# Causal attention: two key blocks' exponentials multiplied in full 32-bit, and a cast written as a two-input step

### Which function is being tuned?

```python
def _L1_attn_ref(x, Wq, Wk, Wv):
    ...
    q = _apply_rope(x @ Wq, cq, sq)
    k = _apply_rope(x @ Wk, ck, sk)
    v = x @ Wv
    q = q.reshape(b, t, ng, npg, h)
    k = k.reshape(b, t, ng, h)
    v = v.reshape(b, t, ng, h)
    att = jnp.einsum('bigph,bjgh->bgpij', q, k) / h ** 0.5
    causal = jnp.tril(jnp.ones((t, t), dtype=bool))
    att = jnp.where(causal, att, -jnp.inf)
    att = jax.nn.softmax(att, axis=-1)
    out = jnp.einsum('bgpij,bjgh->bgpih', att, v)
    return jnp.transpose(out, (0, 2, 1, 3, 4)).reshape(b, t, c)
```

### Which lines change?

In the causal attention the blocks 4 and 6 get neither a high half nor a rest: TensorE multiplies the 32-bit exponentials with 32-bit values in one product for each half of 512 columns that the block reaches. GpSimd copies the 32-bit values of these two blocks for each head into a new buffer, whose other columns VectorE fills once. In the split of the maxima (windowed and causal attention) VectorE's cast of the second part to bf16 becomes rest * 0 + rest, a step with two inputs and the same result.

```diff
--- before.py
+++ after.py
@@ -58,7 +58,8 @@
 SLOTS = 4
 
 REST_FULL = "vpvpvpvp"
-REST_CAUSAL = "vpvpvpvp"
+REST_CAUSAL = "vpvpnpnp"
+DIRECT = tuple(t for t, who in enumerate(REST_CAUSAL) if who == "n")
 BIG = 3.0e38
 TWO_ONES = float(np.array([0x3F803F80], np.uint32).view(np.float32)[0])
 OUTSIDE = -1.0e30
@@ -108,7 +109,7 @@
         g["slots"] = 2 * SLOTS if mode == "window" else SLOTS
 
         g["late"], g["turn"] = mode == "full", {"window": 1, "full": 0, "causal": 6}[mode]
-        g["fills"] = 3 if mode == "window" else 2
+        g["fills"] = {"window": 3, "full": 2, "causal": 4}[mode]
         before["calls"] += calls
         before["init"] += calls * g["fills"]
         before["stores"] += calls * (B // 2) * g["stores"]
@@ -831,6 +832,8 @@
                 r["vb"] = take([SLOTS, g["nt"], Z_ROWS], BF16)
                 r["vr"] = vr_all
                 r["vt"] = take([g["nt"], HD])
+                if g["mode"] == "causal":
+                    r["vf"] = take([SLOTS, len(DIRECT), Z_ROWS])
                 r["p"] = [take([T]) for _ in range(4)]
                 r["high"] = [x.bitcast(BF16)[:, 1:2 * T:2] for x in r["p"]]
                 r["rest"] = [r_work[:, x * T:(x + 1) * T] for x in range(4)]
@@ -842,7 +845,7 @@
             return r
 
         AB = {m: attn_buffers(GEO[m]) for m in GEO}
-        AT_NAMES = ["init", "init_k", "vpad", "vchain", "mx", "red", "neg", "mt", "split", "sc", "exp", "rest_v", "rest_p",
+        AT_NAMES = ["init", "init_k", "vpad", "vchain", "vf", "mx", "red", "neg", "mt", "split", "sc", "exp", "rest_v", "rest_p",
                     "pv", "oev", "chain"]
         AT_DMA = ["load0", "load1", "load2", "load3", "row0", "row1", "row2", "row3", "z0", "z1"]
 
@@ -1013,6 +1016,9 @@
                 link(2, pool.tensor_tensor(R["vt"], v, vb[:, :, 0:HD], ALU.subtract))
                 link(3, pool.tensor_copy(vb[:, :, HD:2 * HD], R["vt"]))
                 link(4, pool.tensor_tensor(vb[:, :, 2 * HD:3 * HD], R["vt"], vb[:, :, HD:2 * HD], ALU.subtract))
+                if g["mode"] == "causal":
+                    for x, t in enumerate(DIRECT):
+                        pool.tensor_copy(R["vf"][:, j % 4, x, 0:HD], v[:, t, :]).then_inc(S["vf"], 1)
                 link(5, pool.tensor_copy(vr[:, :, 0:HD], vb[:, :, 0:HD]))
                 pool.tensor_copy(vr[:, :, HD:2 * HD], R["vt"]).then_inc(S["vpad"], 1)
 
@@ -1138,6 +1144,14 @@
                     return
                 lo = t * P if g["mode"] == "causal" else 0
                 halves = [(half, max(lo, half * CH), (half + 1) * CH) for half in range(2) if lo < (half + 1) * CH]
+                if g["rest"][t] == "n":
+                    if t == DIRECT[0]:
+                        pe.wait_ge(S["vf"], at((g["slots"] * i + j + 1) * len(DIRECT)))
+                    for half, c0, c1 in halves:
+                        last = pe.matmul(bank[0:Z_ROWS, 6 + half, c0 - half * CH:CH], R["vf"][:, j % 4, DIRECT.index(t), :],
+                                         R["p"][t % 4][:, c0:c1], start=False, stop=True, skip_group_check=True)
+                    last.then_inc(S["pv"], 1)
+                    return
                 for half, c0, c1 in halves:
                     pe.matmul(bank[0:Z_ROWS, 6 + half, c0 - half * CH:CH], R["vb"][:, j % 4, t, :],
                               R["high"][t % 4][:, c0:c1], start=(t == 0), stop=(g["mode"] == "causal"),
@@ -1275,7 +1289,8 @@
                 v.scalar_tensor_tensor(out=rest, in0=mt, scalar=-1.0, in1=part[0], op0=ALU.mult,
                                        op1=ALU.subtract).then_inc(S["red"], 1)
                 v.wait_ge(S["red"], at(reduced(i, j) + NS))
-                v.tensor_copy(part[1], rest).then_inc(S["chain"], 1)
+                v.scalar_tensor_tensor(out=part[1], in0=rest, scalar=0.0, in1=rest, op0=ALU.mult, op1=ALU.add
+                                       ).then_inc(S["chain"], 1)
                 v.wait_ge(S["chain"], at(3 * u + 2))
                 v.tensor_tensor(part[2], rest, part[1], ALU.subtract).then_inc(S["chain"], 1)
                 v.wait_ge(S["chain"], at(3 * u + 3))
@@ -1303,6 +1318,8 @@
                 fills += [(R["vf"][:, :, :, HD:3 * HD], 0.0), (R["vf"][:, :, :, 3 * HD:], 1.0)]
             else:
                 fills += [(R["vb"][:, :, :, 3 * HD:], 1.0)]
+                if g["mode"] == "causal":
+                    fills += [(R["vf"][:, :, :, HD:3 * HD], 0.0), (R["vf"][:, :, :, 3 * HD:], 1.0)]
             assert len(fills) == g["fills"]
             for tile, value in fills:
                 v.memset(tile, value).then_inc(S["init_k"], 1)
```

### What does the profiler show before the change?

The page is one execution under the profiler, slowest core; times in us unless marked ns, Lnnn a source line. Parts: engine busy times, 40 slices in busy tenths (PEclk is TensorE's granted clock), DMA queues, the critical chain, the costliest instruction groups (busy, mean ns, idle before and its releaser), DMA issues.

```text
span 2942.1 us, 46938 instructions
## 1 busy us (share of the span) xinstructions
PE 2148.7 (73%) x11683; PEld 1240.1 (42%) x11683; DVE 1930.1 (66%) x3880; ACT 1137.5 (39%) x1904; POOL 1247.7 (42%) x1378
## 2 busy tenths in 40 slices
PE   2559957489787799999995269553899996346763
PEld 1347724367544233333331269531344442336662
DVE  3844454645536688888886424367899996786662
ACT  1324533244533155555553034321344444124441
POOL 5310020300202288888885563434455554553134
PEclk9879978799888699999996589766899999566565
DMA  3554310744303511121114233224122223312232
GB/s 84 207 140 114 80 59 12 272 113 115 99 0 127 182 40 40 40 49 40 40 38 139 81 99 98 64 85 171 35 59 55 54 59 77 101 49 83 80 90 72
DMA packets 225859, 253.31 MB, mean 86 GB/s; under 512 B 33255, under 2 KB 159240, under 8 KB 225228
## 3 DMA queue, kind: packets, MB, share of 16 engines
q1 hardware_dynamic: 216492, 232.68, 27.2%
q0 software_dynamic: 9216, 18.89, 2.4%
HBM read 128.31 MB, written 122.32 MB: 85 GB/s over the span
## 4 chain that ended last, share of the span: by engine, by line
PE 39%; DVE 18%; issue 12%; SPq 9%; POOL 8%; DMA 6%; ACT 3%; DVEq 1%; POOLq 1%; ACTq 1%; PEldq 0%
PE bank L1148 6%; PE bank L1078 6%; PE bank L1142 5%; PE bank L1114 4%; SPq L937 4%; PE bank L1842 3%; DVE work L1253 2%; DMA work<-rows_scr 2%; DVE work L459 2%; POOL rows_scr L1700 2%; PE bank L1441 2%; POOL work L651 2%; PE bank L1448 2%; POOL work L1709 2%; DVE work L434 2%
## 5 line engine op out<-in xcount | busy, mean ns | idle before, releaser
L1206 ACT ACTIVATE work<-bank 128x1024 f32<-128x1024 f32 (+2 forms) x704 | 522.1, 742 | 661.3 <-PE bank L1114 343.5
L1253 DVE TENSOR_REDUCE work<-bank 128x1 f32<-128x512 f32 (+1 forms) x896 | 529.9, 626 | 80.1 <-PE bank L1078 58.8
L908 POOL TENSOR_TENSOR r_work<-work 128x1024 fp32r<-128x1024 f32 (+4 forms) x256 | 425.0, 1660 | 239.4 <-ACT work L1206 239.0
L1078 PE MATMUL bank<-work 96*128 96x512 bf16 (+1 forms) x896 | 334.8, 377 | 57.8 <-DMA work<-v_scr 46.6
L908 DVE TENSOR_TENSOR r_work<-work 128x1024 fp32r<-128x1024 f32 (+3 forms) x256 | 296.4, 1158 | 21.2 <-ACT work L1206 19.8
L1142 PE MATMUL bank<-work 128*64 128x512 bf16 (+1 forms) x896 | 276.8, 378 | 27.7 <-ACT work L1219 22.7
L1148 PE MATMUL bank<-r_work,vr_all 128*64 128x512 f32 (+1 forms) x896 | 296.9, 401 | 0.0
L1114 PE MATMUL bank<-work 99*128 99x512 bf16 (+1 forms) x896 | 269.2, 362 | 0.5 <-ACT work L1206 0.5
L1709 POOL DMA_INDIRECT work<-made_scr,work x128 | 126.5, 988 | 279.7 <-DMA made_scr<-work 193.5
L1250 DVE TENSOR_REDUCE work<-bank 96x4 f32<-96x512 f32 x192 | 131.7, 687 | 154.9 <-PE bank L1073 149.1
L651 POOL TENSOR_TENSOR work<-work 128x352 bf16<-128x352 f32 (+2 forms) x80 | 90.6, 1132 | 266.3 <-DVE work L778 266.3
(11 more groups left out here) (258 smaller groups left out, 4400.2 us busy)
## 6 DMA issues: line engine op xcount, KB each, us to landing
z_scr<-work SPq DMA_DIRECT2D x384, 64.0 KB, 1.9
work<-z_scr SPq DMA_DIRECT2D x96, 256.0 KB, 4.0
work<-k_stack SPq DMA_DIRECT2D x64, 222.0 KB
work<-q_stack SPq DMA_DIRECT2D x64, 216.0 KB
work<-rows_scr SPq DMA_DIRECT2D x108, 128.0 KB, 2.3
made_scr<-work SPq DMA_DIRECT2D x108, 128.0 KB, 1.8
work<-q_stack SPq DMA_DIRECT2D x64, 192.0 KB
work<-k_stack SPq DMA_DIRECT2D x64, 192.0 KB
```

The costliest lines, as they stand in the source:

```text
L908: eng.tensor_tensor(R["rest"][t % 4][:, lo:T], R["p"][t % 4][:, lo:T], R["high"][t % 4][:, lo:T], ALU.subtract).then_inc(S[name], 1)
L1078: last = pe.matmul(o[:, 0:w], R["q"][0:sr, j, t * P:(t + 1) * P], R["k"][0:sr, j, k0:k0 + w], start=True, stop=True)
L1206: act.activation(o, x, ACT.Exp, scale=SCALE).then_inc(S["exp"], 1)
L1253: ins = v.tensor_reduce(R["mh"][:, j % 4, t, k0 // CH:k0 // CH + 1], o[:, 0:w], AX_X, ALU.max)
```

### What were the times without the change?

| | |
|---|---|
| time before, median of 3 runs | 2949.19 us (2946.23 to 2951.24) |
| profiled execution, its own time | 2943.78 us |
| its span | 2942.1 us |
| TensorE / VectorE / ScalarE / GpSimd busy | 2148.7 / 1930.1 / 1137.5 / 1247.7 us |
| causal attention in the span | about 2050 to 2466 us |

### Did it help?

Run time stayed within half a per cent, up by 0.46%.

The changed kernel takes 2963.91 us (median of 6 runs, 2958.84 to 2967.86) against 2950.65 us before (6 runs, 2946.23 to 2951.74): a ratio of 1.0046, 95% interval 1.0033 to 1.0059. It is slower by 13 us. The forecast had been 63 us faster.

A forecast was written before the change was run, and what follows sets the result against it. VectorE was taken to bound the causal attention: 2.49 us off each head, about 79 us for 32, less a fifth for TensorE and GpSimd close behind, gave 63 us; predicted 2886 us, between 2864 and 2914.

The forecast's parts named there:

- VectorE bounds the stage: Causal attention: VectorE, busy 93.6 of 100 us, is the engine hardly ever free; one head takes 12.85 us.
- 2.49 us per head: Causal attention, VectorE: rests of blocks 4 and 6 (1.165 and 0.414 us) plus 0.907 us from the cast; about 79 us.
- pipeline tails: Causal attention: TensorE's 92.1 us of records were said to hold these, so it was read as second.
- the two-input step does not wait for GpSimd: Split of the maxima: the cast waits for GpSimd, the two-input form seems not to; 0.907 us more leaves VectorE.
- The price of 0.279 us: Split of the maxima: time of the same-size two-input step just before the cast, set against the cast's 1.186 us.
- 768 columns of 32-bit products cost 0.88 us: TensorE, blocks 4 and 6: eight 32-bit products with 768 columns took 0.88 us, so 0 to 0.4 us more.
- a fifth off the gain: Causal attention: taken off because TensorE and GpSimd come close behind VectorE, leaving 63 us.
- The 9.7 us that the forecast left VectorE: Causal attention: VectorE's expected time after the change, about 9.7 us.
- The way to the other side: Causal attention: slow 32-bit products or a lower granted clock let TensorE set the head at 13.5 us or more; slower 0.03.
- TensorE's place as second: Causal attention: TensorE, at 92.1 us in its records, was read as second behind VectorE.
- the other half of that rival: Causal attention: the granted clock falls to the lower level and TensorE sets the head; 2970 us, slower 0.03.

### Why was the prediction wrong?

The main cause of the 13 us: in the causal attention the two 32-bit products take TensorE 0.55 us per head more than the four that they replace (1.01 against 0.63 us for block 4, 0.57 against 0.40 us for block 6, from start to start). What left VectorE gave back only 0.15 us, ahead of block 4, and that in three heads of four. From 12.87 us on the mean, a head went to 13.30, and 32 heads make 13.8 us of it, against 13.3 measured. With the cast put back in the split, so with the products alone, the kernel took 2959.56 us (ratio to before 1.0038, 1.0026 to 1.0051). With one bf16 product in place of each 32-bit one, and nothing else in the change altered, it took 2935.66 us.

**That VectorE bounds the stage, so that 2.49 us per head come off.** This step failed most. VectorE's 93.6 busy us in 100 held the time in which its instructions stood waiting for GpSimd (the cast took 1.186 us, and 0.215 us with GpSimd's subtraction cut short), and TensorE's 92.1 were set aside as pipeline tails. In the kernel before, the chain of waits runs over both engines in turn, and VectorE's rests of blocks 4 and 6 (the 32-bit word minus its bf16 half) fall into TensorE's part of it. With these rests left out and TensorE's work unchanged, 7 us came off (2941.87 us, ratio 0.9979) and not the 50 that 1.58 us in 32 heads make. With these rests left out and the wait in the split taken away as well, all that the forecast had counted, 17 us came off (2930.73 us, ratio 0.9933) and not 79. A head then took 12.27 us, and its chain of waits held only TensorE's products and ScalarE's work, above all its 1.01 us copy of the sums. Before, it was 12.91 us: VectorE, with its waits for GpSimd, held the head up by 0.64 us, not 2.49.

**That the two-input step does not wait for GpSimd.** Wrong. In the split of the row maxima into bf16 parts it took 1.323 us where the cast took 1.186, and ended 0.14 us after GpSimd's subtraction, where the cast had ended 0.08 us after it. The price of 0.279 us came from a step of the same form and size that reads one input from PSUM (where TensorE's results lie; the other operands lie in SBUF). With the new step made from PSUM it took 0.28 us under the same subtraction, and the next step, with both inputs in SBUF, waited and took 1.03 us instead. The forecast had seen rightly what the cast waits for: with GpSimd's subtraction cut to 128 columns the two-input step fell to 0.279 us. About half of that wait lay on the path: 13.30 us per head became 12.81, and the kernel took 2947.78 us.

The Trainium skill, "SBUF — State Buffer", section "SBUF: two separate sides", says that VectorE and GpSimd share one pair of ports under an exclusive lock, and that a VectorE instruction with two SBUF inputs needs it against a GpSimd instruction that reads SBUF. This case's traces agree: 1.323 us with both inputs in SBUF, 0.28 us with one in PSUM.

**That 768 columns of 32-bit products cost 0.88 us, so 0 to 0.4 us more.** Mis-sized by half. The eight records of 96 columns that gave 0.88 us were four products: each 32-bit product leaves two records. The count could have told it: the page before has 1536 records of that line, and 2 layers, 32 heads and 12 tiles make 768 products. So 0.88 us paid for 384 columns, and 768 come to 1.76 us at that rate. Measured were 1.01 + 0.57 = 1.58 us, against 1.03 us for what they replaced. Nor had the products a term of their own in the sum: a fifth off the gain, 16 us, stood for all that came close behind VectorE. (The 9.7 us that the forecast left VectorE in a head are 9.5 by its own figures; no number was worked out from them.)

The Trainium skill, "FP8 and Floating Point Precision", section "TensorE Precision Notes", says that a true FP32 product passes the array four times. The times of this case fit that roughly: in the chain of waits a 512-column product took 1.00 us in 32 bits, a bf16 score product of that width 0.22 to 0.23 us, and the bf16 product in block 4's own place 0.34 us.

**The way to the other side** had been named: 32-bit products at a fraction of the rate of the rows, with TensorE setting the head at 13.5 us or more, 2970 us in all. The outcome is close to it, 13.30 us and 2963.91 us, but not by a lower rate: the rows' rate held, and their products had been counted double. It got 3 chances in 100, and the forecast gives no test of TensorE's place as second. The granted clock, the other half of that rival, stayed at 1.00 in the middle of the stage.

### What carries over to other kernels?

Before busy time is taken for a bound, follow the chain of waits through one period of the loop, cut it at events, and ask of each piece which engine is on it: here two engines were busy over 92% each, and all the relief of the one with more in its records was worth 0.64 us of a period of 12.91. Price an instruction from a row with the same kinds of operands, the memory that they lie in included, and check the number of records against the number of instructions in the program. Work taken from an engine in a piece where the chain runs over another one gives little back, and work added to that other one there made this loop longer, however much lighter the first one got.

### What did the runs show of the hardware?

- Whether a VectorE step waits for a GpSimd subtraction on SBUF depended on where its inputs lie: a two-input step on 8x128 took 1.32 us with both inputs in SBUF and 0.28 us with one in PSUM. The cast, with one input, waited too (1.19 to 1.27 us, and 0.215 us with GpSimd's subtraction cut short).
- A 32-bit product of blocks 4 and 6, or of a window layer, shows as two matmul records and two weight loads. The products with the rests and the turn of the maxima, marked f32 too, leave one matmul record each. With 512 columns the 32-bit product held TensorE 1.00 us at a granted clock of 1.00. The bf16 and the rest product of the same block together took 0.63 us from start to start.
